# Deformable attention on one core: gelu and offsets placed between the tile transposes, pixel positions in one operation per axis

### What does this kernel compute?

```python
xn = _bn(x, bn1_g, bn1_b)
q = _gconv1x1(xn, qw)
qg = q.reshape(b * GROUPS, DH, H, W)                       # 16 images of 64 x 32 x 32
off = depthwise_conv(qg, off_dw_w, stride=(4, 4), pad=1)    # 6 x 6 taps, to 8 x 8
off = jax.nn.gelu(off + off_dw_b[None, :, None, None], approximate=False)
off = jnp.tanh(jnp.einsum('bchw,oc->bohw', off, off_pw_w)) * OFF_SCALE   # 4.0
vx = gx[None] + off[:, 0]
vy = gy[None] + off[:, 1]
nx = 2.0 * vx / max(Hd - 1, 1) - 1.0
ny = 2.0 * vy / max(Wd - 1, 1) - 1.0
vgrid_scaled = jnp.stack((nx, ny), axis=-1)
kv = _grid_sample(xn.reshape(b * GROUPS, DH, H, W), vgrid_scaled)   # pixel = (nx + 1) * 16 - 0.5
k = _gconv1x1(kv, kw)
v = _gconv1x1(kv, vw)
pos = grid_q[:, :, None, :] - grid_kv[:, None, :, :]
bias = jnp.sign(pos) * jnp.log1p(jnp.abs(pos))
# then: bias through an MLP of 2 -> 128 -> 128 -> 1, softmax(q k + bias) v, projection, MLP, second attention
```

### What was edited?

TensorE transposes 14 tiles, makes the offsets, and then transposes the last two. ScalarE first runs a gelu on a constant, whose result is later overwritten, so that the table is loaded there; it copies 11 tiles, takes gelu, copies 3 tiles, takes the tanhs, and copies the last 2. The offsets are written to kv and vall, tiles that are otherwise filled only later, since xn is still being read; the second offsets pass through pq in place of pt. The scale by 4, the grid, the scale to (-1, 1) and the scale to pixels are folded into one multiply-add per axis with constants made on the host, and the three operations on the keys likewise into one.

```diff
@@ -155,11 +155,13 @@
 
 
                 flat = xn[:, :, :, :].rearrange("p a b c -> p (a b c)")
-                th_x, th_y, hx, m0, m1, m2 = (flat[:, i * 1024:(i + 1) * 1024] for i in range(6))
+                m3, m4, hx, m0, m1, m2 = (flat[:, i * 1024:(i + 1) * 1024] for i in range(6))
+                th_x = kv[:, :, :, :].rearrange("p n a j -> p (n a j)")
+                th_y = vall[:, :, :].rearrange("p n j -> p (n j)")
                 pos, log_f, sign_f, rest_f = (flat[:, 6144 + i * 512:6144 + (i + 1) * 512] for i in range(4))
                 w1_parts = ao[:, 4, 0:3 * P].rearrange("p (k c) -> p k c", c=P)
 
-                ring_y = [x[:, i * HALF:(i + 1) * HALF] for x in (th_x, m0) for i in range(2)]
+                ring_y = [x[:, i * HALF:(i + 1) * HALF] for x in (m3, m0) for i in range(2)]
                 ring_v = [m1[:, i * HALF:(i + 1) * HALF] for i in range(2)]
                 ring_p = [m2[:, i * HALF:(i + 1) * HALF] for i in range(2)]
 
@@ -191,6 +193,7 @@
                 grid_done = sem(a, "grid_done")
                 feat_steps = sem(a, "feat_steps")
                 pos_ready = sem(a, "pos_ready")
+                table_ready = sem(a, "table_ready")
                 split_steps = sem(a, "split_steps")
                 split_ready = sem(a, "split_ready")
                 columns_set = sem(a, "columns_set")
@@ -248,19 +251,22 @@
                     mm.then_inc(pe_taps_done, 1)
 
                     pe.wait_ge(const_in, 16)
-                    for i in range(B * 8):
-                        b, t = i // 8, i % 8
-                        if i >= 4:
-                            pe.wait_ge(tile_copied, i - 3)
-                        for cc in range(CC):
-                            mm = nc.tensor.transpose(pt[:, i % 4, cc * P:(cc + 1) * P],
-                                                     xn[:, cc, b, t * P:(t + 1) * P], ident)
-                        mm.then_inc(tile_turned, 1)
+
+                    def turn_tiles(first, last):
+                        for i in range(first, last):
+                            b, t = i // 8, i % 8
+                            if i >= 4:
+                                pe.wait_ge(tile_copied, i - 3)
+                            for cc in range(CC):
+                                mm = nc.tensor.transpose(pt[:, i % 4, cc * P:(cc + 1) * P],
+                                                         xn[:, cc, b, t * P:(t + 1) * P], ident)
+                            mm.then_inc(tile_turned, 1)
+
+                    turn_tiles(0, 14)
 
                     pe.wait_ge(gelu_done, 1)
                     pe.wait_ge(q_copied, 2 * NCH)
                     dwf = dw[:, :, :, :].rearrange("p a b c -> p (a b c)")
-                    pe.wait_ge(tile_copied, B * 8)
                     at = _COLS["pw_both"][0]
                     for par in range(2):
                         r = slice(par * DH, (par + 1) * DH)
@@ -271,9 +277,13 @@
                     for v, name in enumerate(("pw_x", "pw_y")):
                         for par in range(2):
                             r = slice(par * DH, (par + 1) * DH)
-                            o = pq[:, 2 + par, :] if v == 0 else pt[:, par, :]
+                            o = pq[:, 2 + par, :] if v == 0 else pq[:, par, :]
+                            if v == 1:
+                                pe.wait_ge(tanh_done, par + 1)
                             at = _COLS[name][0]
                             nc.tensor.matmul(o, small[r, at:at + P], dwf[r, :], start=True, stop=True).then_inc(offset_done, 1)
+
+                    turn_tiles(14, B * 8)
 
                     wtf = wt.rearrange("p t (a n j) -> p t a n j", a=2, n=NCH)
                     for b in range(B):
@@ -311,12 +321,20 @@
                         act.wait_ge(q_done, i + 1)
                         nc.scalar.activation(q[:, b * CC + cc, h * HALF:(h + 1) * HALF], pq[:, i % 4, :],
                                              ACT.Copy).then_inc(q_copied, 1)
-                    for i in range(B * 8):
-                        act.wait_ge(tile_turned, i + 1)
-                        nc.scalar.activation(xnt[:, i // 8, i % 8, :], pt[:, i % 4, :], ACT.Copy).then_inc(tile_copied, 1)
+
+                    def copy_tiles(first, last):
+                        for i in range(first, last):
+                            act.wait_ge(tile_turned, i + 1)
+                            nc.scalar.activation(xnt[:, i // 8, i % 8, :], pt[:, i % 4, :], ACT.Copy).then_inc(tile_copied, 1)
+
+                    act.wait_ge(const_in, 16)
+                    nc.scalar.activation(key[:, 0, :], co("grid_key"), ACT.Gelu).then_inc(table_ready, 1)
+                    copy_tiles(0, 11)
                     dwf = dw[:, :, :, :].rearrange("p a b c -> p (a b c)")
                     act.wait_ge(taps_added, len(dve_taps) + 1)
                     nc.scalar.activation(dwf, dwf, ACT.Gelu, bias=sm("dw_b")).then_inc(gelu_done, 1)
+                    copy_tiles(11, 14)
+                    act.wait_ge(table_ready, 1)
                     for par in range(2):
                         act.wait_ge(offset_done, par + 1)
                         nc.scalar.activation(key[:, 4 * par:4 * par + 4, :].rearrange("p c a -> p (c a)"), pq[:, par, 0:8],
@@ -324,8 +342,9 @@
                     for v, dst in enumerate((th_x, th_y)):
                         for par in range(2):
                             act.wait_ge(offset_done, 2 * v + par + 3)
-                            o = pq[:, 2 + par, :] if v == 0 else pt[:, par, :]
+                            o = pq[:, 2 + par, :] if v == 0 else pq[:, par, :]
                             nc.scalar.activation(dst[:, par * 512:(par + 1) * 512], o, ACT.Tanh).then_inc(tanh_done, 1)
+                    copy_tiles(14, B * 8)
 
                     act.wait_ge(pos_ready, 1)
                     nc.scalar.activation(log_f, pos, ACT.Abs).then_inc(feat_steps, 1)
@@ -410,32 +429,12 @@
                     dwf = dw[:, :, :, :].rearrange("p a b c -> p (a b c)")
                     nc.vector.tensor_tensor(dwf, pq[:, 0, :], dwf, ALU.add).then_inc(taps_added, 1)
 
-                    own = 0
-
-                    def grid_of(dst, grid, waited):
-                        nonlocal own
-                        dve.wait_ge(tanh_done, waited)
-                        g = grid[:, None, :].to_broadcast([P, 2 * NCH, J])
-                        d3 = dst.rearrange("p (n j) -> p n j", j=J)
-                        nc.vector.tensor_scalar(dst, dst, 4.0, None, ALU.mult).then_inc(steps_done, 1)
-                        own += 1
-                        dve.wait_ge(steps_done, 1 + own)
-                        nc.vector.tensor_tensor(d3, d3, g, ALU.add).then_inc(steps_done, 1)
-                        own += 1
-                        dve.wait_ge(steps_done, 1 + own)
-                        nc.vector.tensor_scalar(dst, dst, 2.0 / (HD - 1), -1.0, ALU.mult, ALU.add).then_inc(steps_done, 1)
-                        own += 1
-                        dve.wait_ge(steps_done, 1 + own)
-
                     dve.wait_ge(tanh_done, 2)
                     kf = key[:, :, :].rearrange("p c a -> p (c a)")
-                    nc.vector.tensor_scalar(kf, kf, 4.0, None, ALU.mult).then_inc(split_steps, 1)
+                    nc.vector.scalar_tensor_tensor(out=key[:, :, :], in0=key[:, :, :], scalar=8.0 / (HD - 1),
+                                                   in1=co("grid_key")[:, None, :].to_broadcast([P, 8, 2]),
+                                                   op0=ALU.mult, op1=ALU.add).then_inc(split_steps, 1)
                     dve.wait_ge(split_steps, 1)
-                    nc.vector.tensor_tensor(key[:, :, :], key[:, :, :], co("grid_key")[:, None, :].to_broadcast([P, 8, 2]),
-                                            ALU.add).then_inc(split_steps, 1)
-                    dve.wait_ge(split_steps, 2)
-                    nc.vector.tensor_scalar(kf, kf, 2.0 / (HD - 1), -1.0, ALU.mult, ALU.add).then_inc(split_steps, 1)
-                    dve.wait_ge(split_steps, 3)
                     nc.vector.tensor_tensor(pos.rearrange("p (k i) -> p k i", i=32),
                                             co("query_pos")[:, None, :].to_broadcast([P, 16, 32]),
                                             kf[:, :, None].to_broadcast([P, 16, 32]), ALU.subtract).then_inc(pos_ready, 1)
@@ -446,24 +445,24 @@
                             dve.wait_ge(feat_steps, 3)
                             nc.vector.tensor_tensor(log_f, log_f, sign_f, ALU.mult).then_inc(split_steps, 1)
                         elif i == 1:
-                            dve.wait_ge(split_steps, 4)
+                            dve.wait_ge(split_steps, 2)
                             nc.vector.tensor_copy(ftf[0], log_f).then_inc(split_ready, 1)
                         elif i == 2:
                             dve.wait_ge(split_ready, 1)
                             nc.vector.tensor_tensor(rest_f, log_f, ftf[0], ALU.subtract).then_inc(split_steps, 1)
```

(19 more changed lines are left out.)

### Where does the old version spend its time?

One profiled execution on the slowest core, in us unless ns is written; L12 is line 12 of the kernel. 1 busy time (PEld: TensorE's weight loads), 2 busy tenths in 40 slices (PEclk: granted clock), 3 DMA queues, 4 the chain that ended last, 5 costly groups with the idle time before them and its releaser, 6 DMA issues. The chain is left out here.

```text
span 3394.5 us, 51075 instructions
## 1 busy us (share of the span) xinstructions
PE 3316.9 (98%) x18742; PEld 2017.3 (59%) x18742; DVE 2537.3 (75%) x3117; ACT 2130.9 (63%) x2820; POOL 744.0 (22%) x691
## 2 busy tenths in 40 slices
PE   6999999999999999999999999999999999999999
PEld 3555555555555555555555555554688866674676
DVE  6788888888888888888888888887533345663664
ACT  5677777777777777777777777775222224551553
POOL 1222222222222222222222222222011102230232
PEclk8999999999999999999999999999999999999999
DMA  2000000000000000000000000000100001001010
GB/s 83 6 2 1 2 1 1 2 1 2 2 1 2 1 2 2 1 2 1 2 2 1 2 1 2 1 1 20 68 25 25 13 15 23 20 20 44 20 38 26
DMA packets 24948, 40.90 MB, mean 12 GB/s; under 512 B 12048, under 2 KB 16656, under 8 KB 23696
## 3 DMA queue, kind: packets, MB, share of 16 engines
q1 hardware_dynamic: 24720, 37.80, 3.9%
HBM read 20.62 MB, written 4.59 MB: 7 GB/s over the span
## 5 line engine op out<-in xcount | busy, mean ns | idle before, releaser
L768 DVE SCALAR_TENSOR_TENSOR h1l<-p,h1h 128x1024 fp32r<-128x1024 f32 x1024 | 1205.9, 1219 | 268.7 <-ACT h1h L697 268.0
L697 ACT ACTIVATE h1h<-p 128x1024 fp32r<-128x1024 f32 x1024 | 995.0, 1024 | 496.2 <-PE p L603 496.1
L849 POOL TENSOR_TENSOR xr<-col_x,col_y 128x512 bf16<-128x512 bf16 x512 | 533.3, 1042 | 1780.8 <-PE p L603 1703.6
L615 PE MATMUL ring<-h1h,w2h 128*128 128x512 f32 x2048 | 862.3, 421 | 0.4 <-ACT h L703 0.4
L617 PE MATMUL ring<-h1h,w2l 128*128 128x512 f32 x2048 | 802.1, 392 | 0.0
L616 PE MATMUL ring<-h1l,w2h 128*128 128x512 f32 x2048 | 801.0, 391 | 0.0
L776 DVE TENSOR_SCALAR h<-ring,small 128x512 f32<-128x512 f32 x1024 | 718.9, 743 | 28.5 <-PE ring L617 28.5
L703 ACT ACTIVATE h<-ring,small 128x512 f32<-128x512 f32 x1024 | 704.1, 689 | 20.9 <-PE ring L617 18.0
L615 PEld LDWEIGHTS ring<-h1h,w2h 128*128 128x128 f32 x2048 | 384.1, 188 | 493.0 <-issue 428.3
L627 PE MATMUL sim<-h,small 128*32 128x512 f32 x4096 | 545.5, 605 | 0.0
L617 PEld LDWEIGHTS ring<-h1h,w2l 128*128 128x128 f32 x2048 | 385.0, 188 | 88.8
(11 more groups left out here) (179 smaller groups left out, 2742.4 us busy)
## 6 DMA issues: line engine op xcount, KB each, us to landing
raw<-in_w SPq DMA_DIRECT2D x16, 512.0 KB, 4.5
xs<-in_x SPq DMA_DIRECT2D x4, 1024.0 KB, 9.1
qhl<-qlo SPq DMA_DIRECT2D x16, 256.0 KB, 4.0
khh<-khh SPq DMA_DIRECT2D x16, 256.0 KB, 4.5
kll<-kll SPq DMA_DIRECT2D x16, 256.0 KB, 5.0
out<-xs SPq DMA_DIRECT2D x16, 256.0 KB, 2.0
ao<-in_qkw SPq DMA_DIRECT2D x1, 2048.0 KB, 8.4
ow<-in_ow SPq DMA_DIRECT2D x1, 1024.0 KB, 14.3
```

The source lines that it names most:

```text
L615: nc.tensor.matmul(o, w2h[:, :], h1h[:, u, cols], start=True, stop=False)
L697: nc.scalar.activation(h1h[:, 2 * (s % 2) + jb, :], p1[:, jb, :], ACT.Relu).then_inc(hi_done, 1)
L768: nc.vector.scalar_tensor_tensor(out=h1l[:, u, :], in0=p1[:, jb, :], scalar=0.0, in1=h1h[:, u, :].bitcast(fp32), op0=ALU.max, op1=ALU.subt ...
L849: nc.gpsimd.tensor_tensor(xr[:, s % 2, :, :], col_x[:, r % 2, m, :][:, None, :].to_broadcast([P, HH // 2, WW]), col_y[:, r % 2, m, :][:, : ...
```

### How long did it take before?

| what | us |
|---|---|
| median of 3 runs | 3395.33 |
| lowest, highest | 3393.43, 3396.55 |
| the profiled execution's own time | 3396.34 |
| span of the profiled execution | 3394.5 |
| PE busy in the span | 3316.9 (98%) |
| DVE busy | 2537.3 (75%) |
| ACT busy | 2130.9 (63%) |
| POOL busy | 744.0 (22%) |

### What was predicted before the run?

The prediction took one chain across engines in the first 95 us of 3395 us as the stretch that changes; 3.6 - 1.1 + 2.59 = 5.1 us saved gave 3390.2 us, range 3387.3 to 3393.0 us.

### What happened to the run time?

Change in run time: -0.2%.

The changed kernel takes 3388.62 us, median of 15 runs (3387.06 to 3391.29), against 3395.96 us for 15 runs of the kernel before (3393.43 to 3397.64). The ratio is 0.998, 95% interval 0.9973 to 0.9987, so it is faster by 7.3 us, 0.22% with an interval of 0.13 to 0.27%. The profiled execution took 3388.56 us with a span of 3386.8 us. The forecast was 5.1 us less, at 3390.2 us; the time lies in its range and 1.6 us under its middle.

A forecast was written before the change was run, and what follows sets the result against it.

The forecast's parts named there:

- The sum of 5.1 us: First 95 us: 3.6 us from earlier gelu, less 1.1 us for two last tiles, plus 2.59 us of ScalarE's pixel-row wait.
- a way to lose 15 us: Dense second stage: shifted start moves TensorE's clock recovery, 30 us more at half speed cost 15 us; slower had chance 0.03.

### Why was the prediction right?

The main cause is the chain of the first stage. ScalarE took the finished depthwise sum up 3.6 us late, behind its tile copies and a table load, and waited 2.59 us for ten VectorE operations on the pixel rows. Both are gone, less 1.1 us for two copies that now stand behind the last tanh, and the second stage starts at 89.81 us instead of 94.80 us: 5.0 us of the 7.3 us that were measured.

- Gelu was forecast for 51.95 us and began at 51.95 us; the last tanh for about 57.8 us, it began at 57.81 us; the first distance for 63.5 us, it began at 63.59 us, without a wait. The two tile copies behind the last tanh took 1.08 us (1.1 forecast). The sum of 5.1 us was 4.99 us in the traces. Part of that closeness is luck: the forecast carried the time from gelu to the last tanh over as it was, and TensorE's granted clock there happened to be much the same (0.73 of full speed from gelu to ScalarE's first operation on the features before, 0.77 after). In one execution with 1.00 granted there, without the early table load, this stretch took 5.76 us instead of 7.41 us.
- The early table load carries its whole weight but 0.2 us: with the load put back ahead of gelu, gelu came 6.81 us after the first tile copy instead of 5.72 us. A load costs 1.28 us there, and gelu follows 1.29 us after it starts. The Trainium skill, ScalarE: Activation LUTs, section "What ACT_TABLE_LOAD costs", states 1283 ns for the load and a drain of about 1380 ns at each switch; the load agrees, and the drain is not seen in this kernel, where ScalarE's copy had just ended.
- The two halves of the change overlap. With the pixel rows put back at five VectorE operations per axis, so that the new order stood alone, the second stage began 3.8 us earlier than before; with the old order and one operation per axis the wait of 2.5 us went; together they give 5.0 us, not 6.3 us. In the new order VectorE's ten operations start with the earlier tanhs, while ScalarE's own way to the first distance has the two copies on it, so the wait shrinks from 2.59 us to 0.97 us by itself. While the pixel rows are long, the two copies hide in that wait; with short rows they are paid.
- Putting 4.7 us of unread ScalarE work back on the chain of the changed kernel, with TensorE kept busy through its gaps by unread matmuls, brought the time to 3395.36 us, against 3394.86 us for the kernel before and 3388.78 us for the changed kernel without the added work, both with unread matmuls in the same gaps. So the gain hangs on the length of this chain, within the 3 us to which such medians are known.
- The mechanism was right, and the total was sized 2.2 us too small (5.1 us against 7.3 us). The term left out was TensorE's granted clock. It was named only as a way to lose 15 us; it gave time. Where the second stage starts, twelve second-layer matmuls ran between two groups of first-layer matmuls in 5.83 us before and 4.94 us after, and in 4.0 us in both kernels when unread matmuls kept the clock at its upper level: 0.9 us of the surplus is the lower clock ending earlier in this work. The Trainium skill, TensorE: Matmul & The Clock Gate, Part 1, states that the lower level is the default and that activity on the array releases it; the traces agree, since unread matmuls alone held 1.00 there.
- About 1.4 us of the 7.3 us (7.3 - 5.0 - 0.9) is not settled. In the profiled pair 1.9 us more came in stages that the change does not touch, at steps where the granted clock fell for longer in the execution of before (0.91 against 0.94 in 2740 to 2800 us, 0.97 against 1.00 in 3100 to 3150 us). Those steps are scatter between executions: in the profiled executions of the two kernels with unread matmuls in TensorE's gaps it was the changed kernel that had the lower clock in the same stages, and its lead shrank there from 5.2 us to 2.3 us. By their medians these two kernels differ by 6.1 us, with 5.2 us on the chain. Whether an earlier second stage makes the quicker executions likelier was not shown. The interval of the ratio, 0.9973 to 0.9987, holds 5.9 us as well as 7.3 us.
- The chance of 0.80 was given to a change within 0.2%, and the median lies just beyond it, at 0.22%, with an interval of 0.13 to 0.27%; the outcome at the median had been given 0.17. The sum without the clock was 0.15%; with the 0.9 us it is 0.17%.

### What carries over to other kernels?

In a stage where engines hand one result around, write out for each engine when its next input is ready and when it takes it up: copies that nobody needs yet and a table load between the two are pure delay, and can go into the waits that come after. Cost two improvements of one chain together, because shortening one arm takes slack from the other. When the chain ends in dense matmuls after a gap, the granted clock there is a term of its own, in either direction, and differences of one or two microseconds need several executions or a kernel in which the clock is held.

### What did the runs show of the hardware?

The granted clock entered the chain at a place with few matmuls, the offsets in the first stage. From gelu to the first operation on the features (the absolute value) it took 7.41 us in the changed kernel, with 0.78 granted in 52 to 56 us, and 5.76 us in an execution with 1.00 granted of the same kernel without the early table load; in the kernel before with only the pixel rows at one operation per axis the same section was 1.0 us longer than in the kernel before, with 0.50 against 0.72 in 56 to 60 us. Executions of one program differed by up to 7 us out of 3390 us, and the slowest ones mostly had the lower mean clock: with four unread ScalarE operations added to the chain, three runs at 3396.3 us had 0.991 and eight at 3390.2 to 3393.5 us had 0.993. A 128x512 matmul of unrounded 32-bit floats on 128 rows took two records of 0.43 us each at full clock.
